# Attention's output squares made by ScalarE instead of GpSimd, in a two-layer kernel

## The chip, the cores and the metric

The kernel runs on one core of one Trainium2 chip. Its engines work side by side, each through its own list of instructions in order, and wait for each other with semaphores: TensorE (PE in the profile; PEld is its weight load), VectorE (DVE), ScalarE (ACT), GpSimd (POOL), and SyncE (SP), which issues transfers. The metric is the device time of one execution in microseconds (us).

## What is computed

Two transformer layers over x of 8 batches x 256 tokens x 128 features, in float32: attention, a small gated network, a recurrent mixer, and a network with eight experts, each added to x. The change touches the first only. Per batch, with 16 heads, DK = 16 and DV = 64:

```
q, k, v = l2norm(x_n @ Wq), l2norm(x_n @ Wk), l2norm(x_n @ Wv)   # per head; x_n: x after layer norm
out = square(relu(q @ k.T)) @ v
n   = norm(out)                      # over the 64 features of a head
out = tanh(n) * out / max(n, eps)
x   = x + out @ Wout
```

## The kernel before

The attention phase works a batch in a slot, and a slot in four quads of four heads. The heads' scores go to two PSUM pairs (`sim`), ScalarE applies Relu (`relu`, L523), VectorE multiplies this with the scores (`square`, L687), and TensorE multiplies the result with v into the bank `av` (`values`, L282). ScalarE copies `av` to `ob` in SBUF (`copy_ob`, L531). This unnormalised output is kept for three batches, since its scale follows later.

That scale needs the norm of the output per head. GpSimd squares `ob` into `osq` (`square_ob`, L886), a quad at a time, 128 partitions x 512. One slot later TensorE sums these squares, with those of q and k of the next batch, by a product with a matrix of ones (`norms`, L246). ScalarE copies the sums (`copy_norms`, L541), TensorE transposes them (L252), VectorE reads them out (`read_norms`, L656 and L659) and sums v's squares (`reduce_v`, L670). GpSimd makes the inverse norms by Newton steps (`inverse_norms`, L895 to L914), ScalarE tanh (L535), and GpSimd the product `f_wide` (`factors`, L924). TensorE transposes this (`transpose_rows`, L297), VectorE copies it (L705), and two transfers through DRAM spread it over the partitions. A slot later VectorE multiplies `ob` with it (L698) and TensorE projects (`output`, L309). The last two batches take a shorter way, through a bf16 copy `fT` (`copy_fT`, L547) and a product on TensorE (L302). L2 norms of v enter as a factor on v itself: `scale_v` (L678), two halves a batch.

The order of the work is written out by hand for every engine, in a function `slot(b)` each; no planner or cost sets it. On ScalarE a slot is: ReLU of the next quad, copy of this quad's output, then three v copies with their squares (L498, L500); the second quad the same, then the copy of the norms and the fourth v copy; the third, then the copy of the transposed x (L489); the fourth, then tanh and the copies of q and k (L511 to L515). While attention ends, ScalarE already takes part in the next phase (L1207, L1227). On TensorE the transpose of `f_wide` is the last work of a slot (of slots 1 to 5), ahead of the next slot's scores (L265). On GpSimd a slot is: two squares, the inverse norms, the factors of the batch before, two squares; ahead of slot 6 stands the preparation of later weights.

Of the kernel before, what the change touches and what calls it, by code (L numbers as in the profile page):

```python
# [10 lines left out]
ALU = mybir.AluOpType  # L11
ACT = mybir.ActivationFunctionType
# [3 lines left out]
BATCH, T = 8, 256  # L16
# [71 lines left out]
QUADS = HEADS // 4  # L88
# [3 lines left out]
def attention_phase(nc, block, x_in, Wq, Wkv, Wout, ident_in, pick_in, sel_in, halves_in, x_res, sem_of, load_next, prepare_next, ahead, wkv):  # L92
# [6 lines left out]
    with ExitStack() as ctx:  # L99
        def sb(name, shape, dt=F32):  # L100
            return ctx.enter_context(nc.sbuf_tensor("at_" + name, shape, dt))
# [32 lines left out]
        ob = [sb(f"ob{i}", [P, PAIRS, T]) for i in range(3)]  # L134
        osq = [sb(f"osq{i}", [P, PAIRS, T]) for i in range(2)]
# [33 lines left out]
        ns_done, ns_copied, nst_done, ns_read = sem("ns_done"), sem("ns_copied"), sem("nst_done"), sem("ns_read")  # L169
# [3 lines left out]
        av_done, ob_ready, osq_ready = sem("av_done"), sem("ob_ready"), sem("osq_ready")  # L173
# [288 lines left out]
        def _(act):  # L462
# [54 lines left out]
            def relu(Q, halves_of=range(2)):  # L517
                for half in halves_of:
                    n = 2 * Q + half
                    if n > 3:  # L520
                        act.wait_ge(av_done, n - 3)
                    act.wait_ge(sim_done, n + 1)
                    nc.scalar.activation(attn[n % 4][:, :, :, :].rearrange("p e j t -> p e (j t)"), sim[half][:, :, :],  # L523
                                         ACT.Relu).then_inc(relu_ready, 1)

            def copy_ob(Q):
                b, n = Q // QUADS, Q % QUADS
                act.wait_ge(av_done, 2 * Q + 2)
                if n == 0 and b > 2:
                    act.wait_ge(out_done, b - 2)  # L530
                nc.scalar.copy(ob[b % 3][:, 2 * n:2 * n + 2, :], av[:, :].rearrange("p (s t) -> p s t", s=2)).then_inc(ob_ready, 1)  # L531

            def tanh(b):
                act.wait_ge(n_ready, b + 1)
                nc.scalar.activation(th[:, :, :], norm[:, :, :], ACT.Tanh).then_inc(tanh_ready, 1)  # L535
# [7 lines left out]
            def copy_fT(b, bank):  # L543
                act.wait_ge(fT_done, b + 1)
                if b > LATE:
                    act.wait_ge(bc_done, 4 * (b - LATE))
                nc.scalar.copy(fT[:, :], bank[:, :].bitcast(BF16)[:, 0:T]).then_inc(fT_ready, 1)  # L547

            def attend(Q):
                if Q + 1 < QUADS * BATCH:  # L550
                    relu(Q + 1)
                copy_ob(Q)

            def slot(b):
                nxt, far = b + 1 <= LAST, b + 2 <= LAST
                attend(4 * b)
                if b - 2 >= LATE:
                    copy_fT(b - 2, m2)
                if nxt:
                    copy_v(b + 1, 0, m0)  # L560
                    copy_v(b + 1, 1, m1)
                    copy_v(b + 1, 2, m2)
                attend(4 * b + 1)
                if b == 1:
                    nc.scalar.preload_act_table_set("exp_and_others")
                copy_norms(b + 2, m1)
                if nxt:
                    copy_v(b + 1, 3, m0)
                attend(4 * b + 2)
                if far:  # L570
                    copy_xT(b + 2, m0)
                if nxt:
                    attend(4 * b + 3)
                if b > 1:
                    tanh(b - 1)
                if far:
                    keep_qk(b + 2, 0, m0)
                    keep_qk(b + 2, 1, m2)
                if b == 1:
                    tanh(0)  # L580
# [30 lines left out]
                slot(b)  # L611
            ahead.normalize_f(act, 0)
            copy_ob(QUADS * BATCH - 1)
            ahead.copy_f(act, 0, xt)
            copy_fT(LAST - 1, m2)
            ahead.silu_of(act, 0, 0, g_bank)
# [4 lines left out]
            ahead.copy_f(act, 1, xt)  # L621
            ahead.silu_of(act, 1, 0, g_bank)
            tanh(LAST)
            ahead.normalize_f(act, 2)
            ahead.silu_of(act, 1, 1, g_bank)
# [9 lines left out]
        def _(dve):  # L635
# [133 lines left out]
            def x_stats(n):  # L769

                first, end = X_GROUPS[n]
                for t in range(first, end):
                    for n, (at, _) in enumerate(X_PARTS):
                        if t == at:
                            dve.wait_ge(x_loaded[n], 16)
                    link.done(v.bn_stats(stats[:, t, :], xr[:, t, :]))
                link.wait()
                for t in range(first, end):
                    last = v.bn_aggr(mv[:, t, :], stats[:, t, :])
                    if t < end - 1:  # L780
                        link.done(last)
                last.then_inc(var_ready, 1)
# [77 lines left out]
        def _(pool):  # L860
            g = nc.gpsimd
# [15 lines left out]
                half = slice(j * 512, (j + 1) * 512)  # L877
                g.tensor_tensor(sq_v[:, 0, half], v_raw[0][:, 0, half], v_raw[0][:, 0, half], ALU.mult).then_inc(osq_ready, 1)

            def square_ob(Q):  # L880
                b, n = Q // QUADS, Q % QUADS
                if n == 0 and b > 1:
                    pool.wait_ge(ns_done, b + 1)
                pool.wait_ge(ob_ready, Q + 1)
                o = ob[b % 3][:, 2 * n:2 * n + 2, :]
                g.tensor_tensor(osq[b % 2][:, 2 * n:2 * n + 2, :], o, o, ALU.mult).then_inc(osq_ready, 1)  # L886

            def inverse_norms(n, out_of, qk_of):

                pool.wait_ge(ns_read, n)  # L890
# [26 lines left out]
            def factors(b):  # L917

                pool.wait_ge(tanh_ready, b + 1)
                if b:  # L920
                    pool.wait_ge(fT_done, b)
                if b < LATE:
                    pool.wait_ge(consts_ready, 4)
                    g.tensor_tensor(f_wide[:, 0:HEADS * TPB].rearrange("p (h t) -> p t h", t=TPB), th[:, :, :], inv_n[:, :, :],  # L924
                                    ALU.mult).then_inc(f_ready, 1)
                    return
                part = [f_parts[:, :, c * HEADS:(c + 1) * HEADS] for c in range(3)]
                link(g.tensor_tensor(f[:, :, :], th[:, :, :], inv_n[:, :, :], ALU.mult))
                link(g.tensor_copy(part[0], f[:, :, :]))
                link(g.tensor_tensor(f_rest[:, :, :], f[:, :, :], part[0], ALU.subtract))  # L930
                link(g.tensor_copy(part[1], f_rest[:, :, :]))
                g.tensor_tensor(part[2], f_rest[:, :, :], part[1], ALU.subtract).then_inc(f_ready, 1)

            def slot(b):
                nxt = b + 1 <= LAST
                square_ob(4 * b)
                square_ob(4 * b + 1)
                inverse_norms(b + 2, b - 1 if b else None, b + 1 if nxt else None)
                if b:
                    factors(b - 1)  # L940
                square_ob(4 * b + 2)
                square_ob(4 * b + 3)

            for j in range(V0_SQUARES):
                square_v0(j)
# [2 lines left out]
            for b in range(BATCH):  # L948
                if b == LAST - 1:
                    prepare_next(pool, nc.gpsimd)  # L950
                slot(b)
# [1400 lines left out]
```

## Time and profile before

| | |
|---|---|
| median of 3 runs | 403.31 us (400.83 to 403.33) |
| profiled execution | 401.43 us, its span 399.6 us |
| TensorE matmul busy | 344.3 us (86%) |
| VectorE busy | 278.4 us (70%) |
| ScalarE busy | 232.9 us (58%) |
| GpSimd busy | 178.0 us (45%) |
| chain that ended last | TensorE 56%, VectorE 23%, ScalarE 11%, GpSimd 1% |
| mean granted TensorE clock | 0.948 of full |

Attention takes about the first 240 us of the span. Busy shares are averages over stages with different limits; the chain is the path of waits followed back from the last instruction. A line of the timeline that says x2 holds two instructions of one kind in a row, with the time from the start of the first to the end of the last. A start can lie slightly ahead of the end of the instruction before it, since an engine begins the next one while the last drains.

### The profile page before, as it was taken

The numbers are of one execution on the slowest core, as the hardware profiler recorded it, in microseconds if no ns is written. First come the engines' busy times: TensorE is split into PE (matmuls) and PEld (weight loads), VectorE is DVE, ScalarE is ACT, GpSimd is POOL, SyncE is SP. The second block draws the span as 40 slices with busy tenths as digits, with TensorE's granted clock in tenths as the row PEclk, the third lists the DMA queues.
The fourth block names the chain that finished last, engine by engine and source line by source line (L and its number), as shares of the span: only waits on it lengthen the run. The fifth ranks groups of instructions, "written<-read, shape, count | busy, mean of one in ns | idle before, by whom it ended". The sixth has DMA issues, their size and how long they took to land.

```text
span 399.6 us, 6819 instructions
## 1 busy us (share of the span) xinstructions
PE 344.3 (86%) x2418; PEld 217.0 (54%) x2418; DVE 278.4 (70%) x646; ACT 232.9 (58%) x419; POOL 178.0 (45%) x320
## 2 busy tenths in 40 slices
PE   7989997999999999998798989797896568999900
PEld 5655554575575756656465755363733343788800
DVE  3787684867959688686976477889877975455514
ACT  3887995749758595783546335959855630344400
POOL 2413728255382744898461402400009104777750
PEclk9999999999999999999999999999987885999985
DMA  8500000401204030040000002910010002255337
GB/s 245 121 2 2 0 2 2 107 2 55 54 3 105 2 93 16 6 105 0 2 2 0 2 1 63 320 62 1 2 57 0 0 2 79 85 160 158 97 113 248
DMA packets 24101, 23.74 MB, mean 59 GB/s; under 512 B 3202, under 2 KB 20291, under 8 KB 23811
## 3 DMA queue, kind: packets, MB, share of 16 engines
q1 hardware_dynamic: 21058, 18.69, 17.2%
q0 software_dynamic: 1376, 2.78, 2.6%
q10 hardware_dynamic: 1632, 1.84, 1.3%
q8 instruction: 19, 0.31, 0.3%
q14 instruction: 16, 0.12, 0.1%
HBM read 17.70 MB, written 5.67 MB: 58 GB/s over the span
## 4 chain that ended last, share of the span: by engine, by line
PE 56%; DVE 23%; ACT 11%; issue 4%; DMA 3%; POOL 1%; POOLq 0%; ACTq 0%; DVEq 0%
PE at_av L282 8%; PE at_misc L231 7%; PE at_misc L309 7%; PE at_sim L265 6%; DVE at_attn L687 5%; PE mo_h L2148 4%; PE mo_y L2166 3%; PE at_misc L246 3%; ACT at_attn L523 2%; DVE at_v_raw L678 2%; DVE at_z L670 2%; DVE at_ob L698 2%; PE mi_yf L1199 1%; PE at_sim L1199 1%; DVE ah_lm_stats L1261 1%
## 5 line engine op out<-in xcount | busy, mean ns | idle before, releaser
L687 DVE TENSOR_TENSOR at_attn<-at_sim,at_attn 128x1024 f32<-128x1024 f32 x64 | 75.4, 1217 | 27.3 <-ACT at_attn L523 26.9
L523 ACT ACTIVATE at_attn<-at_sim 128x1024 f32<-128x1024 f32 x64 | 62.8, 1045 | 39.8 <-PE at_sim L265 39.8
L282 PE MATMUL at_av<-at_attn,at_v_raw 128*64 128x256 f32 x512 | 63.3, 390 | 0.7 <-DVE at_v_raw L678 0.7
L886 POOL TENSOR_TENSOR at_osq<-at_ob 128x512 f32<-128x512 f32 x32 | 39.0, 1229 | 55.1 <-ACT at_ob L531 55.0
L282 PEld LDWEIGHTS at_av<-at_attn,at_v_raw 128*64 128x64 f32 x512 | 34.4, 138 | 26.0 <-issue 9.2
L265 PE MATMUL at_sim<-at_q,at_k 32*128 32x256 f32 x512 | 39.6, 408 | 3.3 <-DVE at_attn L687 2.2
L2205 ACT ACTIVATE mo_hT<-mo_h,mo_b 128x320 f32<-128x320 f32 x32 | 16.3, 527 | 31.5 <-PE mo_h L2148 18.5
L265 PEld LDWEIGHTS at_sim<-at_q,at_k 32*128 32x128 f32 x512 | 24.5, 186 | 16.4 <-DVE at_attn L687 8.4
L309 PE MATMUL at_misc<-at_w_out,at_ob 128*128 128x128 f32 x256 | 30.4, 277 | 1.7 <-DVE at_ob L698 1.7
L231 PE MATMUL at_misc<-at_w_kv,at_xnT 128*128 128x512 f32 x64 | 31.8, 617 | 0.0
L309 PEld LDWEIGHTS at_misc<-at_w_out,at_ob 128*128 128x128 f32 x256 | 29.3, 192 | 3.9 <-issue 3.9
L1452 POOL TENSOR_TENSOR mi_above<-mi_above,mi_number 128x336 f16<-128x336 f16 x2 | 1.5, 748 | 60.3 <-DVE mi_above L1922 60.3
L670 DVE TENSOR_REDUCE at_z<-at_sq_v 128x16 f32<-128x1024 f32 x16 | 19.5, 1216 | 5.6 <-ACT at_sq_v L500 4.2
L498 ACT COPY at_v_raw<-at_misc 128x512 f32<-128x512 f32 x32 | 19.3, 602 | 6.7 <-PE at_misc L231 6.6
L678 DVE TENSOR_TENSOR at_v_raw<-at_v_raw,at_key_factor 128x1024 f32<-128x1024 f32 x16 | 22.1, 1388 | 0.8 <-POOL at_key_factor L906 0.8
L2103 POOL DMA_INDIRECT mo_xe<-mo_rows,ro_source x20 | 19.1, 957 | 7.4 <-issue 5.8
L531 ACT COPY at_ob<-at_av 128x512 f32<-128x512 f32 x32 | 19.7, 614 | 2.1 <-PE at_av L282 2.0
L2122 POOL DMA_INDIRECT mo_answers<-mo_ye,mo_to x18 | 17.9, 997 | 5.5 <-issue 4.6
L500 ACT ACTIVATE at_sq_v<-at_misc 128x512 f32<-128x512 f32 x30 | 18.9, 629 | 0.0
L231 PEld LDWEIGHTS at_misc<-at_w_kv,at_xnT 128*128 128x128 f32 x64 | 10.8, 189 | 13.2 <-issue 12.7
L895 POOL TENSOR_SCALAR at_zx<-at_z 128x128 f32<-128x128 f32 (+2 forms) x9 | 5.7, 631 | 27.1 <-DVE at_z L670 18.4
L2166 PE MATMUL mo_y<-mo_w,mo_hT 128*128 128x128 f32 x128 | 16.5, 281 | 0.0
(316 smaller groups left out, 709.1 us busy)
## 6 DMA issues: line engine op xcount, KB each, us to landing
at_spread_f<-at_f_dram SPq DMA_DIRECT2D x10, 512.0 KB, 5.9
mo_w<-in_L_ffn_w SPq DMA_DIRECT2D x16, 256.0 KB, 3.4
mo_answers<-mo_zero SPq DMA_DIRECT2D x2, 1024.0 KB, 8.0
mo_got<-mo_answers SPq DMA_DIRECT2D x6, 256.0 KB, 4.1
mo_rows<-ro_rows SPq DMA_DIRECT2D x4, 276.0 KB, 2.3
at_w_kv<-in_L_attn_Wkv ACTq DMA_DIRECT2D x1, 640.0 KB, 4.7
x_res<-in_L_attn_tokens SPq DMA_DIRECT2D x2, 256.0 KB, 5.5
at_w_out<-in_L_attn_Wout SPq DMA_DIRECT2D x1, 512.0 KB, 8.3
```

The lines of the kernel that those rows point to most:

```text
L231: mm(bank[:, :], xnT[b % 2][:, t * P:(t + 1) * P], w_v[:, half * 8:(half + 1) * 8, :], start=True, stop=True).then_inc(v_done, 1)
L265: last = mm(sim[h // 2][:, h % 2, j * T:(j + 1) * T], k[b % 2][n % 2][at, n // 2, j * P:(j + 1) * P], q[b % 2][at, n // 2, :], start=True, ...
L282: last = mm(av[e * DV:(e + 1) * DV, half * T:(half + 1) * T], v_raw[b % 2][:, j, h * DV:(h + 1) * DV], attn[(2 * Q + half) % 4][:, e, j, : ...
L309: last = mm(bank[:, t * P:(t + 1) * P], ob[b % 3][:, s, t * P:(t + 1) * P], w_out[:, s, :], start=s == 0, stop=s == PAIRS - 1)
L498: copied = nc.scalar.copy(v_raw[b % 2][:, t, half], bank[:, :])
L523: nc.scalar.activation(attn[n % 4][:, :, :, :].rearrange("p e j t -> p e (j t)"), sim[half][:, :, :], ACT.Relu).then_inc(relu_ready, 1)
L531: nc.scalar.copy(ob[b % 3][:, 2 * n:2 * n + 2, :], av[:, :].rearrange("p (s t) -> p s t", s=2)).then_inc(ob_ready, 1)
L670: v.reduce_sum(z[:, at:at + HEADS], sq_v[:, t, :].rearrange("p (h d) -> p h d", d=DV), AX.X).then_inc(vsum_ready, 1)
L678: v.tensor_tensor(heads, heads, key_factor[b % 2][:, :, own].unsqueeze(3).to_broadcast([P, TPB, HEADS // 2, DV]), ALU.mult).then_inc(v_sca ...
L687: v.tensor_tensor(r, sim[half][:, :, :], r, ALU.mult).then_inc(attn_ready, 1)
L886: g.tensor_tensor(osq[b % 2][:, 2 * n:2 * n + 2, :], o, o, ALU.mult).then_inc(osq_ready, 1)
L2166: done = mm(rows, hT[e % 2][:, k, slot:slot + P], w2[e % W2_RING][:, k, :], start=k == 0, stop=k == KB - 1)
```

## The change

`square_ob` moves from GpSimd's list to ScalarE's. It comes directly behind every `copy_ob`, as an activation Square from `ob` to `osq`, and waits for that copy; its other wait, for the sums that read the same half of `osq` two batches before, stays. GpSimd's slot is left with the inverse norms and the factors. The semaphore is the same, and the sums read the same tiles.

```diff
+            def square_ob(Q):
+                b, n = Q // QUADS, Q % QUADS
+                if n == 0 and b > 1:
+                    act.wait_ge(ns_done, b + 1)
+                act.wait_ge(ob_ready, Q + 1)
+                groups = slice(2 * n, 2 * n + 2)
+                nc.scalar.activation(osq[b % 2][:, groups, :], ob[b % 3][:, groups, :], ACT.Square).then_inc(osq_ready, 1)
...
                 copy_ob(Q)
+                square_ob(Q)
...
             copy_ob(QUADS * BATCH - 1)
+            square_ob(QUADS * BATCH - 1)
             ahead.copy_f(act, 0, xt)
...
-            def square_ob(Q):
-                b, n = Q // QUADS, Q % QUADS
-                if n == 0 and b > 1:
-                    pool.wait_ge(ns_done, b + 1)
-                pool.wait_ge(ob_ready, Q + 1)
-                o = ob[b % 3][:, 2 * n:2 * n + 2, :]
-                g.tensor_tensor(osq[b % 2][:, 2 * n:2 * n + 2, :], o, o, ALU.mult).then_inc(osq_ready, 1)
...
             def slot(b):
                 nxt = b + 1 <= LAST
-                square_ob(4 * b)
-                square_ob(4 * b + 1)
                 inverse_norms(b + 2, b - 1 if b else None, b + 1 if nxt else None)
                 if b:
                     factors(b - 1)
-                square_ob(4 * b + 2)
-                square_ob(4 * b + 3)
```

## Rows read from the trace of the kernel before

**Rows 1.** Page, costliest groups: line, engine, operation, tiles | busy, mean ns | idle before.
```profile
L886 POOL TENSOR_TENSOR at_osq<-at_ob 128x512 f32<-128x512 f32 x32 | 39.0, 1229 | 55.1 <-ACT at_ob L531 55.0
```
**Rows 2.** Chain of waits: start us, length us, work; first and last of five.
```profile
84.69 3.81 PE at_misc L309 x32
...
180.75 3.81 PE at_misc L309 x32
```
**Rows 3.** Timeline of a slot's end, 161 to 167 us: start us, length us, instruction [idle before].
```profile
161.55 1.49 PEld L282 LDWEIGHTS at_av<-at_attn,at_v_raw 128*64 128x64 f32 x16 [0.33 <-issue]
...
163.54 0.59 ACT L531 COPY at_ob<-at_av 128x512 f32<-128x512 f32 x1
164.03 0.23 ACT L535 ACTIVATE at_th<-at_norm 128x32 f32<-128x32 f32 x1
164.39 0.25 POOL L924 TENSOR_TENSOR at_f_wide<-at_th,at_inv_n 128x32 f32<-128x32 f32 x1 [0.51 <-POOL at_inv_n L914]
...
164.60 3.02 POOL L886 TENSOR_TENSOR at_osq<-at_ob 128x512 f32<-128x512 f32 x2
165.04 1.68 DVE L678 TENSOR_TENSOR at_v_raw<-at_v_raw,at_key_factor 128x1024 f32<-128x1024 f32 x1
165.04 0.14 PEld L297 LDWEIGHTS at_misc<-at_ident,at_f_wide 128*128 128x128 f32 x1
...
165.46 0.74 PEld L265 LDWEIGHTS at_sim<-at_q,at_k 32*128 32x128 f32 x16 [0.28 <-DVE at_attn L687]
...
166.77 1.49 PEld L282 LDWEIGHTS at_av<-at_attn,at_v_raw 128*64 128x64 f32 x16 [0.57 <-DVE at_v_raw L678]
```
**Rows 4.** Timeline, ScalarE, near 255 us: L1718 and L1720 each wait for the instruction before.
```profile
254.95 0.63 ACT L1718 ACTIVATE mi_soft<-mi_soft 128x512 f32<-128x512 f32 x1
255.61 0.63 ACT L1720 ACTIVATE mi_soft<-mi_soft 128x512 f32<-128x512 f32 x1
256.15 1.63 ACT L1207 ACTIVATE ah_xf<-x_res,ah_lf_shift,ah_lf_rstd 128x128 f32<-128x128 f32 x4
```
**Rows 5.** Timeline of slot 0, 32 to 35 us.
```profile
32.72 0.67 ACT L531 COPY at_ob<-at_av 128x512 f32<-128x512 f32 x1
...
33.30 0.37 ACT L541 COPY at_squares<-at_misc 128x256 f32<-128x256 f32 x1
...
34.44 0.74 PEld L265 LDWEIGHTS at_sim<-at_q,at_k 32*128 32x128 f32 x16 [0.17 <-DVE at_attn L687]
```
**Rows 6.** Timeline of slot 1, 48 to 54 us, ScalarE.
```profile
48.13 0.65 ACT L498 COPY at_v_raw<-at_misc 128x512 f32<-128x512 f32 x1
...
53.56 1.28 ACT L565 ACT_TABLE_LOAD   x1
```
**Rows 7.** Timeline of the middle of slot 5, 151 to 155 us.
```profile
151.93 0.37 ACT L541 COPY at_squares<-at_misc 128x256 f32<-128x256 f32 x1 [0.78 <-PE at_misc L246]
...
154.07 1.22 DVE L670 TENSOR_REDUCE at_z<-at_sq_v 128x16 f32<-128x1024 f32 x1 [0.42 <-ACT at_sq_v L500]
```
**Rows 8.** Timeline where GpSimd and VectorE meet; two answers by line: duration ns min/median/max.
```profile
65.23 1.24 DVE L678 TENSOR_TENSOR at_v_raw<-at_v_raw,at_key_factor 128x1024 f32<-128x1024 f32 x1 [0.62 <-POOL at_key_factor L906]
65.35 1.23 POOL L913 TENSOR_TENSOR at_norm<-at_z,at_zy 128x32 f32<-128x32 f32 x1
...
189.01 0.24 POOL L930 TENSOR_TENSOR at_f_rest<-at_f,at_f_parts 128x32 f32<-128x32 f32 x1
189.06 1.28 DVE L678 TENSOR_TENSOR at_v_raw<-at_v_raw,at_key_factor 128x1024 f32<-128x1024 f32 x1
...
L678 DVE TENSOR_TENSOR at_v_raw<-at_v_raw,at_key_factor x16: 1214/1313/1680, 22.9 to 193.7; 128x1024 f32<-128x1024 f32 x16
...
L698 DVE TENSOR_TENSOR at_ob<-at_ob,at_spread_f x20: 677/684/778, 80.0 to 179.8; 128x512 f32<-128x512 f32 x20
```
**Rows 9.** Timeline of slot 7 and behind it.
```profile
193.30 0.11 PEld L302 LDWEIGHTS at_misc<-at_fT,at_sel 128*128 128x128 bf16 x2 [0.92 <-ACT at_fT L547]
...
211.01 0.59 ACT L1227 COPY ah_xfT<-at_sim 128x512 f32<-128x512 f32 x1 [0.34 <-PE at_sim L1168]
```

## The prediction

> **What bounds the kernel now.** I read the page first, then the chain of waits, then the timeline of one batch slot. The page's costliest groups show the work that moves: 32 squares on GpSimd, 39.0 us, and 55.1 us in which GpSimd merely waited for them; nothing waits for their end [rows 1]. So 39 us of GpSimd time are not 39 us of the kernel.
>
> In the chain of waits the output projections return at a fixed spacing: first at 84.69, fifth at 180.75, so four slots of 24.01 us [rows 2]. Within such a slot TensorE is nearly always the engine that the chain runs through; it leaves TensorE only for short hand-overs, and those decide what the change is worth. The timeline of a slot's end has the one that matters most [rows 3]: ScalarE copies the output (163.54), makes tanh (164.03), GpSimd makes the product `f_wide` (164.39) and then starts two squares (164.60); VectorE scales v (165.04, 1.68 us instead of 1.21); TensorE transposes `f_wide` (165.04), makes scores (165.46), and waits 0.57 us for VectorE's v before the values (166.77).
>
> **The change, part by part.**
>
> *Removed.* 32 GpSimd squares of 1.04 us. Gain on the path: only what they make others wait. The squares at 164.60 lengthen `scale_v` from 1.21 to 1.68, and this delays the values in four slots: at most 4 x 0.46 = 1.8 us [rows 3]. It is not additional to what follows, since it counts only if TensorE is then ready earlier.
>
> *Added.* One Square per quad on ScalarE, behind a wait on the copy just made. No SBUF-to-SBUF Square of 128x512 is in the trace; the nearest are ScalarE's functions of the same size from SBUF that wait for the instruction before them [rows 4]: 254.95 + 0.63 to 255.61 is a gap of 0.03, the duration is 0.63, and the next one starts 0.54 after 255.61. Today ScalarE's next instruction starts 0.49 behind the copy (163.54 to 164.03) [rows 3]. With the Square it starts 0.59 + 0.03 + 0.54 = 1.16 behind it: 0.67 us more each time that ScalarE is not waiting anyway; 0.72 to 0.75 where the copy is the longer one of a full queue. The bounds are zero (ScalarE was idle there) and that. 32 x 0.67 = 21 us of work, so the question is where it stands in the open.
>
> *Slots 0 and 1.* ScalarE is fed ahead here. In slot 0 the copy at 32.72 is followed at 33.30 by the copy of the norms; the Square makes that 0.66 later, 0.75 with what the first quad's Square leaves. TensorE had 0.4 of slack less than that: its next scores, at 34.44, wait for the transposed norms and come at 34.8, **0.4 us** [rows 5]. In slot 1 ScalarE runs without a gap from the keys to the v copies: 48.13 directly behind the output's copy, the table load at 53.56 directly behind another, then the norms' copy [rows 6]. The Square ahead of q is covered but for 0.09 (q waited for TensorE), those of quads 4 and 5 are open, 0.72 + 0.66. This delays the norms, so the scores and v's sums, with nothing to absorb it: **1.5 us**. The fourth one of the slot adds 0.1 through tanh. Together **2.0 us**.
>
> *The middle of slots 2 to 6.* ScalarE idles 0.78 ahead of the norms' copy, and VectorE 0.42 ahead of v's second reduction, which leads to the output projection [rows 7]. Two Squares before that copy cost 0.2 (left over from the slot's end) + 0.36 + 0.66 = 1.2 in the worst case, 0.78 of it in the wait, and the 0.3 to 0.4 that are left fall into VectorE's 0.42 and the v projection that TensorE has to finish anyway. I take **0** where TensorE is late itself (next part), 0.1 a slot where it is not. The third Square precedes the copy of xT, with several us to spare.
>
> *The end of slots 2 to 5: the step that decides.* Here the Square stands ahead of tanh. `f_wide` starts at 163.54 + 0.59 + 0.03 + 0.54 + 0.23 + 0.13 (tanh's end to `f_wide` now) = 165.06; `scale_v` starts at 165.04, tied to the same ReLUs. They meet. What happens then is in [rows 8]: GpSimd's product of the same shape at 65.35, 0.12 behind a `scale_v` (65.23), took 1.23 instead of 0.25 and ended 0.11 behind it; one at 189.01, 0.05 ahead of a `scale_v`, took 0.24. So the later of the two waits for the whole of the earlier. Who wins a level start: VectorE's two-input product takes 0.68 for 512 elements and 1.21 for 1024, so 1.07 is streaming and at most 0.14 lies outside, at both ends together. Blocked GpSimd outlives `scale_v` by 0.11 with 0.25 of its own, so 0.14 is GpSimd's way to the data plus `scale_v`'s tail. GpSimd's way to the data is therefore no shorter than VectorE's, and it must start first to win. At 0.02 behind it loses. Then `f_wide` ends at 165.04 + 1.21 + 0.11 = 166.36, the transpose starts at 166.42, the scores 0.14 (its own weight load) to 0.42 (as now) later, and the values 0.74 + 0.33 behind these [rows 3]: 167.63 to 167.91 instead of 166.77, so 0.86 to 1.14. The row stands nearer to the upper end, since TensorE waits for nothing in those 0.42 that this would spare. I take **1.1 us a slot, 4.3 us** for four slots (`f_wide` is made five times, the first time late enough to miss `scale_v`). Queued behind this wait on TensorE is everything: scores, values, v projection. Its delay gives ScalarE 1 us, which covers the other Squares of the slot.
>
> The Trainium skill, page "SBUF — State Buffer", section "Who interferes with whom", says that VectorE instructions with two SBUF inputs and GpSimd's reads exclude each other for a whole instruction, and that the order of issue decides who blocks; by this rule too `f_wide` waits if it is second, about 1.1 us a slot, and if it is first the sum loses that term. The trace agrees (1.23 against 0.25 at 65.35).
>
> *Slots 6 and 7, and behind.* In slot 6 the factors are late too but TensorE needs them only a slot half later: 0. In slot 7 the Square stands between the output's copy and that of `fT`, for which TensorE already waits 0.92 at 193.30 ahead of its next scores [rows 9]: **0.7 us**, all in the open. The last Square precedes a copy (211.01) that had waited 0.34 for TensorE, so **0.2 us**. GpSimd's preparation of the later weights starts some us earlier; nothing waits for it, 0.
>
> **Sum:** 2.0 + 4.3 + 0.7 + 0.2 = 7.2 us. The profiled execution took 401.43, so 408.6. The median of the runs is 403.31, 1.9 above it; on that, 410.5. The runs lie in two groups (400.8 and 403.3); I forecast between, **409.5 us**.
>
> **The rivals.**
>
> *GpSimd gets to the data first.* If the next ScalarE instruction follows the Square a few hundredths sooner, or if a level start goes the other way, `f_wide` ends at 165.3, the transpose is 0.34 late, `scale_v` ends 0.3 earlier than now, and the values come at 166.87, 0.1 late. Sum 2.0 + 0.4 + 0.7 + 0.2 = 3.3: 404.7 on the profiled execution, 406.6 on the median, within 1%. For it: the gap is 0.02 us and copied from another shape. Against: the bound above. Chance 0.26.
>
> *The Squares hide and VectorE's relief shows: not slower.* Place: `scale_v` at 165.04, 1.21 instead of 1.68; price -0.46 in four slots, -1.8: 399.6 to 401.5. It decides if ScalarE's Squares cost less than the waits beside them: if the transpose of `f_wide` and the wait for `fT` stay within 0.1 of now. Against it: ScalarE has no idle time in slots 0 and 1 and TensorE waits for it at 193.30. Chance 0.06.
>
> *More than forecast.* The new gaps on TensorE, or a Square that brings table loads (1.28 each [rows 6]; Square already runs from the loaded tables, so I doubt it), lead to 413 and more. Chance 0.06. The forecast keeps 0.62.
>
> **How the numbers follow.** The range goes from the first rival's lower value to the forecast's with both upper ends (4 x 1.14, the higher base): 404.5 to 412. About 1% is what a measurement tells from no change. Slower by over 1%: forecast, the last rival, and a few hundredths of the first, 0.68. Within 1%: 0.29. Faster: 0.03.
>
> **What will show it.** After the change: (1) GpSimd's busy time 39 us less, ScalarE's about 20 more; (2) spacing of the output projections 25.1 instead of 24.01 (24.1 in the first rival, 23.6 in the second); (3) the `f_wide` product 1.3 us long instead of 0.25 in four slots, and `scale_v` 1.21; (4) the norms' copy of slot 1 1.9 us later; (5) the wait of TensorE for `fT` in slot 7 1.6 instead of 0.92. I am wrong if `f_wide` stays at 0.25, or if the first two slots end on time.

## The result, and the profile after

The change makes the kernel slower by about 1.2%: median of 5 runs 407.97 us (407.50 to 409.24) against 403.31 (400.83 to 403.43), ratio 1.0125 with a 95% interval of 1.0085 to 1.0164. Timed again later it was 409.73 against 403.22, ratio 1.0161 (1.0115 to 1.0207). A ratio leaves out executions over 1.5% slower than the fastest of their kernel, while a median is of all, so here and below the two can differ. The profiled execution took 407.63 us, its span 405.4, against 401.43 and 399.6.

Of these 6.2 us, 5.8 lie in the span and 0.4 outside it. The part outside is steady: time less span is 1.75 to 1.88 us in every execution of the kernel before and of each version below that keeps some Squares on GpSimd, and 2.20 to 2.32 in every execution of those that keep none. The forecast had no term for it, and its cause stays open.

The page after the change. The squares stand with ScalarE, and GpSimd is busy for 143.3 us instead of 178.0. That is 34.7 less and not the 39.0 of the squares, since a GpSimd instruction that waits for VectorE counts as busy. GpSimd's share of the chain of waits has risen from 1% to 6%. Only 1.3 points of that are the change's doing, four pieces of `f_wide` of 1.33 us; most of the rest, some 15 us from 358 us on, lies in the network with experts, where the chain of the kernel before runs mostly through TensorE, and says nothing of the change.

```profile
PE 346.2 (85%) x2418; PEld 217.3 (54%) x2418; DVE 275.0 (68%) x646; ACT 251.4 (62%) x451; POOL 143.3 (35%) x288
...
PE 52%; DVE 17%; ACT 12%; issue 7%; POOL 6%; DMA 4%; POOLq 0%; ACTq 0%; DVEq 0%
...
L539 ACT ACTIVATE at_osq<-at_ob 128x512 f32<-128x512 f32 x32 | 20.2, 631 | 1.4
```

The chain of waits after the change (start us, length us, work), with the first and the fifth output projection, which answer to [rows 2], and between them one of the four places where the chain now runs through `f_wide`. The spacing is (184.66 - 84.68) / 4 = 25.00 us instead of 24.02: 3.9 us for four slots.

```profile
84.68 3.81 PE at_misc L309 x32
...
92.99 1.33 POOL at_f_wide L926
...
184.66 3.81 PE at_misc L309 x32
```

The end of slot 5 in the timeline, which answers to [rows 3]:

```profile
166.48 0.59 ACT L531 COPY at_ob<-at_av 128x512 f32<-128x512 f32 x1
...
167.09 0.63 ACT L539 ACTIVATE at_osq<-at_ob 128x512 f32<-128x512 f32 x1
167.63 0.21 ACT L543 ACTIVATE at_th<-at_norm 128x32 f32<-128x32 f32 x1
...
167.97 1.32 POOL L926 TENSOR_TENSOR at_f_wide<-at_th,at_inv_n 128x32 f32<-128x32 f32 x1 [1.15 <-issue]
167.98 1.22 DVE L688 TENSOR_TENSOR at_v_raw<-at_v_raw,at_key_factor 128x1024 f32<-128x1024 f32 x1
...
169.35 0.14 PEld L297 LDWEIGHTS at_misc<-at_ident,at_f_wide 128*128 128x128 f32 x1 [1.40 <-POOL at_f_wide L926]
...
169.61 0.74 PEld L265 LDWEIGHTS at_sim<-at_q,at_k 32*128 32x128 f32 x16
...
170.69 1.49 PEld L282 LDWEIGHTS at_av<-at_attn,at_v_raw 128*64 128x64 f32 x16 [0.33 <-issue]
```

Read it down. The Square starts 0.03 behind the end of the copy and tanh 0.54 behind the Square's start. `f_wide` and `scale_v` start within 0.01 us of each other. `scale_v` takes its undisturbed 1.22 us, `f_wide` 1.32 instead of 0.25, and it ends 0.1 behind `scale_v`. TensorE's weight load for the transpose has waited 1.40 us for it. Nothing on ScalarE waits here.

TensorE's clock has to be taken out before stages are compared. Stretches of both traces (length, busy time and number of instructions by engine, then the granted clock), first of the kernel before:

```profile
68.30:71.70 3.40, 3.40 (x26) 1.93 (x22) 0.82 (x2) 1.79 (x2) 1.38 (x2) 0.50 0.08 25
```

and of the kernel after:

```profile
194.50:198.00 3.50, 3.50 (x18) 1.52 (x14) 3.47 (x10) 1.68 (x3) 0.78 (x4) 0.51 0.00 0
```

The granted clock is 0.50, the lower of its two levels (1.2 GHz), for 3.4 us in either (0.51 over the slightly longer second stretch), but in different places: before, behind the stall at `f_wide` of slot 1; after, in slot 7. Each fall costs about 1.5 us where it lies (values of 16 matmuls in 3.43 us instead of 1.95). In a second profile of the changed kernel it lay at 205 us. So the fall near 68 us did not return with the change, and another came later; the two cancel nearly in the total and would mislead in a comparison of one stage.

With that, where the 5.8 us of span went, by the position of the same instruction in both traces:

| stretch | forecast | measured |
|---|---|---|
| slots 0 and 1 | +2.0 | +1.6; it is 1.9 if one allows for attention's own start, 0.24 earlier |
| clock fall of slot 2, gone | not forecast | -1.6 |
| `f_wide` behind `scale_v`, slots 2 to 5 | +4.3 | +3.9 |
| slot 7, copy of `fT` | +0.7 | +0.7 |
| clock fall in slot 7, new | not forecast | +1.4 |
| GpSimd's square near 207 us gone | not seen | -0.8 |
| last Square of the phase | +0.2 | +0.4 |
| the rest of the span | 0 | +0.2 |

The last row is small by chance: behind attention the distance between the two traces swings between 4.6 and 6.2 us, as stretches at the lower clock fall in one trace or the other.

### The profile page after: what moved, and what is told of

Read it like the earlier page. It is cut to its first block, busy times and chain, and to the rows that moved or that the text cites. A ratio compares the mean times of both kernels' runs of the same rounds, so it can differ in the third digit from the quotient of the medians.

```text
span 405.4 us, 6818 instructions
## 1 busy us (share of the span) xinstructions
PE 346.2 (85%) x2418; PEld 217.3 (54%) x2418; DVE 275.0 (68%) x646; ACT 251.4 (62%) x451; POOL 143.3 (35%) x288
## 4 chain that ended last, share of the span: by engine, by line
PE 52%; DVE 17%; ACT 12%; issue 7%; POOL 6%; DMA 4%; POOLq 0%; ACTq 0%; DVEq 0%
PE at_av L282 8%; PE at_misc L309 7%; PE at_sim L265 7%; PE at_misc L231 7%; ACT at_attn L523 3%; POOL mo_answers L2120 3%; DVE at_attn L697 2%; PE at_misc L246 2%; DVE at_z L680 2%; PE mo_y L2164 2%; DVE at_ob L708 2%; POOL at_f_wide L926 1%; PE mi_yf L1197 1%; PE at_sim L1197 1%; DVE ah_lm_stats L1259 1%
## 5 line engine op out<-in xcount | busy, mean ns | idle before, releaser
L265 PE MATMUL at_sim<-at_q,at_k 32*128 32x256 f32 x512 | 38.7, 401 | 3.3 <-DVE at_attn L697 2.2
L539 ACT ACTIVATE at_osq<-at_ob 128x512 f32<-128x512 f32 x32 | 20.2, 631 | 1.4
L688 DVE TENSOR_TENSOR at_v_raw<-at_v_raw,at_key_factor 128x1024 f32<-128x1024 f32 x16 | 19.5, 1226 | 0.5 <-POOL at_key_factor L908 0.5
L500 ACT ACTIVATE at_sq_v<-at_misc 128x512 f32<-128x512 f32 x30 | 18.5, 617 | 0.0
```

The lines of the kernel that those rows point to most:

```text
L265: last = mm(sim[h // 2][:, h % 2, j * T:(j + 1) * T], k[b % 2][n % 2][at, n // 2, j * P:(j + 1) * P], q[b % 2][at, n // 2, :], start=True, ...
L539: nc.scalar.activation(osq[b % 2][:, groups, :], ob[b % 3][:, groups, :], ACT.Square).then_inc(osq_ready, 1)
L688: v.tensor_tensor(heads, heads, key_factor[b % 2][:, :, own].unsqueeze(3).to_broadcast([P, TPB, HEADS // 2, DV]), ALU.mult).then_inc(v_sca ...
```

## The experiments

Two theories stood against each other. **The meeting:** what costs is that the Square delays tanh by 0.6 us, which brings a 0.25 us GpSimd instruction level with a long VectorE instruction that reads two operands from SBUF. **The load:** what costs is 20 us of added work on ScalarE.

### Tanh first

```diff
                 copy_ob(Q)
-                square_ob(Q)
+                if Q % QUADS < 3 or Q < 2 * QUADS:
+                    square_ob(Q)
...
                 if b > 1:
                     tanh(b - 1)
+                if nxt and b > 1:
+                    square_ob(4 * b + 3)
```

> The changed kernel, but in slots 2 to 6 ScalarE makes tanh first and the fourth quad's Square behind it. All 32 Squares stay on ScalarE. My theory (the Square ahead of tanh brings f_wide level with scale_v, and GpSimd waits for VectorE): f_wide is back at 0.25 us in all four slots, 0.65 ahead of scale_v, scale_v stays 1.21, and the output projections return every 23.8 to 24.1 us instead of 24.98; about 3.9 us less than the changed kernel, 404. Rival (it is the 0.67 us of each Square on ScalarE that lengthens the slots): nothing is taken off ScalarE, so the spacing stays within 0.2 of 24.98 and the time at 408.

The chain of waits of this version has the projections 23.93 us apart ((156.56 - 84.78) / 3):

```profile
84.78 3.81 PE at_misc L309 x32
...
156.56 3.81 PE at_misc L309 x32
```

and its answer on `f_wide` (duration ns min/median/max) has no long one left:

```profile
L929 POOL TENSOR_TENSOR at_f_wide<-at_th,at_inv_n x5: 252/252/260, 69.2 to 164.2; 128x32 f32<-128x32 f32 x5
```

All 32 Squares are still on ScalarE. The load theory falls for these slots, and the meeting accounts for all of the 0.98 us a slot. (The fourth spacing is 24.02: in slot 5 `scale_v` meets GpSimd's preparation of later weights and takes 1.47.) The total was not that clear: 406.57 us, ratio 1.0089 (1.0032 to 1.0145), on a chip on which executions of the kernel before scattered from 399.7 to 408.2. So I timed it again, beside the changed kernel on one chip.

> The changed kernel itself, unchanged, again, beside the version with tanh first on the same chip, since single executions scatter by several us on some chips. Expected: 1.0 to 1.6% over before, as the first time (1.25%).

> The version with tanh ahead of the fourth Square again, timed beside the changed kernel. By the traces its last attention projection starts 3.9 us earlier than the changed kernel's. If nothing behind it gives this back, the median is 3 to 5 us under the changed kernel's; if TensorE's clock behind the attention phase settles the total, less than 2 us.

Changed 409.73 us, tanh first 405.42: 4.3 us less, where the trace has 3.9. Against before the ratios are 1.0161 (1.0115 to 1.0207) and 1.0055 (1.0018 to 1.0091). The stage's gain arrives in the total; two swapped operations are worth 1% here. This rests on the medians, of 6 and 12 executions. The single profiled ones don't show it: with tanh first the last attention projection starts 3.9 us earlier in the first pair and 2.3 in the second (which has one more clock fall in attention), but both leads are used up by 301 us, where that version has stretches at the lower clock near 260 and 295 us that the changed kernel's two profiles lack.

### Tanh late, and nothing added

The same meeting, brought about in the kernel before without any Square on ScalarE:

```diff
                 if s == 0:
                     nc.scalar.copy(q[b % 2][:, :, :], two)
+                    if b > 3:
+                        tanh(b - 3)
...
-                if b > 1:
+                if b > 1 and not far:
                     tanh(b - 1)
```

> The kernel before, with its squares on GpSimd, and one thing moved: in slots 2 to 5 tanh comes behind ScalarE's copy of q instead of ahead of it. ScalarE does no more than before. My theory: tanh starts about 1 us later, f_wide then falls into scale_v, is 0.9 to 1.2 us long, and the projections return every 24.9 to 25.1 us: about 3.9 us slower than before, 407. Rival (ScalarE's added work is the cause): with no work added, spacing stays at 24.0 to 24.1 and the time within 1 us of before.

```profile
168.06 1.22 DVE L680 TENSOR_TENSOR at_v_raw<-at_v_raw,at_key_factor 128x1024 f32<-128x1024 f32 x1
168.09 0.23 ACT L537 ACTIVATE at_th<-at_norm 128x32 f32<-128x32 f32 x1
168.46 0.93 POOL L926 TENSOR_TENSOR at_f_wide<-at_th,at_inv_n 128x32 f32<-128x32 f32 x1 [1.53 <-issue]
...
169.44 0.14 PEld L297 LDWEIGHTS at_misc<-at_ident,at_f_wide 128*128 128x128 f32 x1 [1.41 <-POOL at_f_wide L926]
```

That is the timeline of slot 5. `f_wide` starts 0.40 into `scale_v` and takes 0.93 us, so it ends 0.1 behind `scale_v` as in the changed kernel. The spacing is 25.00 us ((159.75 - 84.75) / 3), the same as with the change. It took 409.31 us, ratio 1.014 (1.0019 to 1.0261). How late `f_wide` falls into `scale_v` does not matter, since the end is set by `scale_v`: a meeting costs the same at 0.00 and at 0.40. The forecast of 25.0 holds, and the load theory, which had 24.0 to 24.1 here, falls a second time.

### How small a lead decides

```diff
+                if n == 3 and 1 < b < LAST:
+                    nc.scalar.activation(flat_out[:, 0:CUT], flat_in[:, 0:CUT], ACT.Square).then_inc(osq_part, 1)
...
                 if b > 1:
                     tanh(b - 1)
+                if nxt and b > 1:
+                    square_rest(b)
```

> The changed kernel, but in slots 2 to 6 the fourth quad's Square is cut: 448 of its 512 columns ahead of tanh, the other 64 behind it. The same work and one instruction more. f_wide should start some 0.05 us earlier than in the changed kernel, 0.05 ahead of scale_v. My theory, that the one that starts first has the way to SBUF: f_wide 0.25 us long in all four slots, scale_v lengthened by about 0.1, spacing 24.1 to 24.3 instead of 24.98, 3 to 3.5 us less in all. Rival (the delay is in proportion to ScalarE's work ahead of tanh): 0.05 earlier makes every slot 0.05 shorter, spacing 24.9.

With 448 columns (a single execution), the timeline of slot 5:

```profile
166.94 0.25 POOL L940 TENSOR_TENSOR at_f_wide<-at_th,at_inv_n 128x32 f32<-128x32 f32 x1 [1.07 <-issue]
167.00 1.28 DVE L702 TENSOR_TENSOR at_v_raw<-at_v_raw,at_key_factor 128x1024 f32<-128x1024 f32 x1
```

A start 0.055 earlier makes `f_wide` 1.07 shorter, lengthens `scale_v` by 0.06, and the spacing is 24.13 us ((158.69 - 86.29) / 3). In proportion it would have been 24.95.

> As the cut at 448 columns, with 480 ahead of tanh and 32 behind: f_wide should start about 0.03 ahead of scale_v (the cut at 448 gave 0.055, the whole Square 0.003 ahead or 0.002 behind). If whoever starts first has the way, f_wide is 0.25 long and the spacing 24.1 to 24.2. If GpSimd needs a lead of more than 0.03 (its way to the data being longer than VectorE's), f_wide is 1.3 long and the spacing 25.0. I expect the first; nothing between the two.

480 columns: leads of 0.026 to 0.029 us in the four slots, `f_wide` 0.25 us long in all of them, `scale_v` 1.31, spacing 24.13.

> 496 columns ahead of tanh and 16 behind: f_wide 0.015 to 0.02 ahead of scale_v. The same two outcomes, and I expect the second with a chance of one half, since a lead of 0.003 was lost in the changed kernel. A spacing in between would show that the two engines share the way instead of shutting each other out.

496 columns: the leads differ by a few nanoseconds from slot to slot, and the outcome with them. Slots 2 and 4 in the timeline:

```profile
93.28 1.34 POOL L940 TENSOR_TENSOR at_f_wide<-at_th,at_inv_n 128x32 f32<-128x32 f32 x1 [1.16 <-issue]
93.29 1.22 DVE L702 TENSOR_TENSOR at_v_raw<-at_v_raw,at_key_factor 128x1024 f32<-128x1024 f32 x1
...
143.27 0.25 POOL L940 TENSOR_TENSOR at_f_wide<-at_th,at_inv_n 128x32 f32<-128x32 f32 x1 [1.15 <-issue]
143.28 1.31 DVE L702 TENSOR_TENSOR at_v_raw<-at_v_raw,at_key_factor 128x1024 f32<-128x1024 f32 x1
```

The four leads are 13, 10, 16 and 11 ns; GpSimd wins the one at 16 and loses the others, and the spacings that follow are 25.00, 25.00, 24.13 and 25.00. There is nothing between the two outcomes. This agrees with the Trainium skill, page "SBUF — State Buffer", section "Who interferes with whom": the later one is blocked until the other has finished. What that page calls the order of issue is, for this pair and by these starts, a lead of GpSimd between 13 and 16 ns.

### Slots 0 and 1

```diff
+        ON_POOL = [Q for Q in range(QUADS * BATCH) if Q < 2 * QUADS]
...
             def square_ob(Q):
+                if Q in ON_POOL:
+                    return
```

This is ScalarE's function; GpSimd has the same for the quads of the list, in the old places and with a semaphore of its own.

> The changed kernel with the squares of the first two batches (8 quads) made by GpSimd as before; the other 24 stay on ScalarE. My theory (in slots 0 and 1 ScalarE has no gap, so each Square is in the open): the norms' copy of slot 1 is back at 54.9 instead of 56.4, and slot 1 ends 1.6 us earlier; slots 2 to 5 stay at 24.98. If TensorE's clock did nothing else, 1.6 us less than the changed kernel. But the changed kernel did not show the clock fall of 68 us that the kernel before had; if the fall comes back with the earlier timing, it costs 1.6 and the time is the same as the changed kernel's. Rival (the Squares there are covered): slot 1 ends within 0.3 of the changed kernel.

ScalarE's timeline around the table load in slot 1, first of the changed kernel:

```profile
54.45 0.63 ACT L539 ACTIVATE at_osq<-at_ob 128x512 f32<-128x512 f32 x1
55.10 1.28 ACT L574 ACT_TABLE_LOAD   x1
56.39 0.37 ACT L549 COPY at_squares<-at_misc 128x256 f32<-128x256 f32 x1
```

then of this version:

```profile
53.62 1.28 ACT L581 ACT_TABLE_LOAD   x1
54.92 0.37 ACT L556 COPY at_squares<-at_misc 128x256 f32<-128x256 f32 x1
```

The norms' copy is back at 54.9 and slot 1 ends 1.56 earlier (`f_wide` at 67.50 instead of 69.06). The clock fall at 68.3 us is back too, at the place where the kernel before had it, and takes 1.6 us, so the projection of slot 2 starts at 84.76, as in the changed kernel. The fall at 194.6 us is there as well. The total is 407.89, ratio 1.0152 (1.0028 to 1.0275), not to be told from the changed kernel's. Here the load theory is right: where ScalarE has no gap, each Square is in the open. Both halves of the expectation held, but that an earlier slot and the fall go together rests on single profiles; with tanh first, the fall was at 70 us in one profile and absent there in another.

### Slot 7

```diff
                 copy_ob(Q)
+                if Q == QUADS * LAST:
+                    copy_fT(LAST - 2, m2)
                 square_ob(Q)
```

> The changed kernel, but in slot 7 the copy of fT comes ahead of the first quad's Square. My theory: TensorE's wait for fT ahead of the scores is back at 0.9 from 1.6 us, so the copy of fT starts 0.5 behind the output's copy instead of 1.2 and slot 7's scores 0.7 earlier; slots 0 to 6 are those of the changed kernel (25.0 us each). Rival (TensorE waits for something else there, VectorE's scores for one): the wait for fT shrinks and another of the same length takes its place, the scores come as late as in the changed kernel.

The timeline of the changed kernel in slot 7, which answers to the first of [rows 9]:

```profile
197.71 0.59 ACT L531 COPY at_ob<-at_av 128x512 f32<-128x512 f32 x1 [1.82 <-PE at_av L282]
198.39 0.63 ACT L539 ACTIVATE at_osq<-at_ob 128x512 f32<-128x512 f32 x1
198.93 0.35 ACT L555 COPY at_fT<-at_misc 128x256 bf16<-128x256 bf16 x1
199.33 0.11 PEld L302 LDWEIGHTS at_misc<-at_fT,at_sel 128*128 128x128 bf16 x2 [1.60 <-ACT at_fT L555]
```

and of this version:

```profile
199.57 0.58 ACT L531 COPY at_ob<-at_av 128x512 f32<-128x512 f32 x1 [0.35 <-PE at_av L282]
200.06 0.38 ACT L555 COPY at_fT<-at_misc 128x256 bf16<-128x256 bf16 x1
200.32 0.64 ACT L539 ACTIVATE at_osq<-at_ob 128x512 f32<-128x512 f32 x1
200.49 0.11 PEld L302 LDWEIGHTS at_misc<-at_fT,at_sel 128*128 128x128 bf16 x2 [0.92 <-ACT at_fT L555]
```

TensorE's wait is 1.60 with the Square first and 0.92 with it second, and the scores follow directly in both. The 0.7 us is shown, and from the fifth projection to the sixth it is 22.88 us, against 22.94 before. (This is a single execution, of 408.27 us. It had clock falls at 8 and at 73 us, so it says nothing about totals.)

### All three moves, and a version shared by place

> Three moves at once on the changed kernel: tanh ahead of the fourth quad's Square (slots 2 to 6), the squares of the first two batches and the very last one on GpSimd, and the copy of fT ahead of the Square in slot 7. 23 Squares stay on ScalarE. My theory: the terms add up. Norms' copy of slot 1 at 54.9; projections every 23.93 us; slot 7 and the tail as before or 0.8 better, since GpSimd's square that held a short VectorE instruction for 0.8 us near 207 in the kernel before is gone. Start of the last attention projection: 244.9 (changed kernel) less 3.9 + 0.7 + 0 to 1.6 (as TensorE's clock falls or not), about 239 to 240.3, against 239.3 before. Total within 1% of before, so equal for the measurement. If ScalarE's load itself counted, it would stay 2 to 4 us slower.

The projections come 23.92 us apart ((156.31 - 84.55) / 3), and the last one of the phase starts at 238.1, against 239.3 before and 244.9 after. Median 400.25 us against 402.20, ratio 0.9944 (0.9911 to 0.9977): a little faster than the kernel before, where I had expected no difference. 23 of the 32 Squares are on ScalarE.

For the version shared by place, the third Square moves behind the copy of the transposed x, and the first two of a batch go back to GpSimd:

```diff
+        ON_POOL = [Q for Q in range(QUADS * BATCH) if Q < 2 * QUADS or Q % QUADS < 2 or Q == QUADS * BATCH - 1]
...
                 if far:
                     copy_xT(b + 2, m0)
+                if 1 < b < LAST:
+                    square_ob(4 * b + 2)
```

> The squares shared by place: GpSimd makes those of the first two quads of every batch (and all of batches 0 and 1, and the last), ScalarE the third behind the copy of the transposed x, where it has 4 to 5 us free, and the fourth behind tanh. 11 Squares of 32 on ScalarE. Neither GpSimd's squares nor f_wide meet the scale_v that TensorE waits for, and nothing is added on ScalarE ahead of the norms' copy. Theory: the projections return every 23.75 to 23.85 us, under the 24.02 of before and the 23.93 of the version with tanh first; 1 us less over four slots and 0.8 less near 207, so 1 to 2 us faster than before (0.4%), which these runs can barely tell. Rival (the relief of scale_v is worth nothing since TensorE is the bound): 24.0.

Its chain of waits:

```profile
86.16 3.81 PE at_misc L314 x32
...
157.49 3.81 PE at_misc L314 x32
```

23.78 us a slot, as forecast, 0.24 under before. Median 401.57 against 402.20, ratio 0.9948 (0.9909 to 0.9987). Its slots are 0.14 shorter than those of the version with three moves, but the two intervals overlap nearly wholly; which is better, these runs don't tell. Both beat the kernel before by about 0.5% by the ratios. For the shared version that is weaker than it looks: its median over all 12 executions is only 0.16% lower.

The 0.24 a slot is what the relief of `scale_v` (1.68 to 1.22) is worth: half of its 0.46, since the scores ahead of the values then set the end. With tanh first but all Squares on ScalarE it is 0.09: the values come 0.24 earlier there too, but 0.15 is lost again at the transpose of the norms (L252), ahead of which ScalarE has made the slot's first two Squares.

## Why the prediction was right, point by point

**The step that decides** was right in mechanism, place and sign: `f_wide` meets `scale_v` and loses. The reckoned start was 0.02 behind; it was level, between 3 ns ahead and 5 ns behind in both profiles of the changed kernel. The bound, that GpSimd must start first to win, was what carried the forecast, and it was right: leads of up to 13 ns lost, which a rule of who starts first would have got wrong. That the case fell on this side was also luck. The reckoned 0.02 comes out of a sum of six numbers rounded to 0.01, two of them taken from other instructions, and `f_wide` was 16 ns of lead away from the other outcome; the sum could not resolve that, and the chance of 0.26 for the rival says so. The size was 0.98 a slot instead of 1.1: the scores follow the transpose's weight load by 0.26, not by 0.42 as in [rows 3]. I had taken the upper part of 0.14 to 0.42 with the reason that TensorE waits for nothing in those 0.42, and that reason was wrong.

**Slots 0 and 1**: 1.9 of 2.0. The norms' copy of slot 1 came at 56.39, 1.5 later instead of 1.9; attention's own start was 0.24 earlier (its 31st matmul at 12.12 instead of 12.36). The experiment on it gives 1.6 for both slots.

**The middle of the slots** at 0 was right: the norms' copy comes 20.19 behind the projection (104.87 - 84.68) instead of 19.21 ([rows 7] for slot 5), which is the 0.98 of the slot's start and nothing more. Where TensorE is not late, the forecast had 0.1 a slot, and the version with tanh first shows 0.15.

**Slot 7** was right at 0.7, and the last Square at 0.2 was 0.4.

**What was missed.** First, a gain of 0.8 us: VectorE's short instruction at 206.95 in the kernel before,

```profile
206.95 0.96 DVE L76 SCALAR_TENSOR_TENSOR ah_lf_a<-ah_lf_rstd 128x8 f32<-128x8 f32 x1
```

took 0.96 instead of 0.17 since a GpSimd square had started 0.10 ahead of it at 206.85. It stood on the path, and the prediction had looked for such meetings at `scale_v` only. Second, the clock: the forecast treated its falls as fixed. They wander, within a kernel as well, and each moves a stage by 1.5 us. Third, the 0.4 us outside the span.

**The cost of a Square** itself, taken from functions of the same size, was right: 0.03 gap (0.09 in six of the 32), 0.63 length (0.629 to 0.632 for all 32), next start 0.54 later in 24 of them. The first sign, that GpSimd would be busy 39 us less and ScalarE 20 more, came out as 34.7 and 18.5.

**The total.** On the profiled execution the sum gave 408.6 and 407.63 was measured. Of the forecast terms those measured come to 3.9 + 1.9 + 0.7 + 0.4 = 6.9 against 7.2; the missed gain, the earlier start, the clock and the 0.2 of the rest make the 5.8 of the span. The median 407.97 lies 1.5 under the 409.5 forecast between the two bases. By the medians the change cost 4.7 us, and 6.5 when timed again, against 7.2. The upper end of the range, 412, is not what the prediction derives it from: with 4 x 1.14 and the higher base its terms give 410.8.

The rival in which GpSimd gets to the data first (406.6 on the median) was 16 ns away: the cut at 480 columns is that rival made real, with 24.13 us a slot against the 24.1 it gave. The rival in which the Squares hide and the relief shows was wrong for this placement; its price, -0.46 a slot, turned out at -0.24 where it could show.

## What to carry to other kernels

When work is moved off GpSimd, look at what the receiving engine does next for GpSimd: a 0.25 us instruction that comes 0.6 us later can fall behind a 1.2 us VectorE instruction with two SBUF operands, and whoever waits for it pays nearly the whole of the other (0.98 us here). List the starts of GpSimd's short instructions against those of VectorE's two-operand ones ahead of and after the move; a crossing is a step of a microsecond, not a slope. And give the small operation that another engine waits for its place ahead of the bulk work that nobody waits for yet.

## What the runs showed of the hardware

- GpSimd's 128x32 factor product (`f_wide`, and `f` in its place in slot 6) met `scale_v` closely in seven profiles. It won in all 11 meetings in which it led by 16 ns or more (5 at 55 to 56 ns, 5 at 26 to 29, 1 at 16), and lost in all 24 in which it led by 13 ns or less (4 with the cut at 496 columns; 20 with the whole Square ahead of tanh, between 3 ns ahead and 5 ns behind, in four profiles).
- This bound is not one for every pair. GpSimd's `mi_slot_base` (L1441 in the kernel before), which reads one operand from SBUF, led VectorE's product of two SBUF operands into `mi_past` (L1847) by 12 to 17 ns in seven of the profiles, three times by 17, and took 1.29 us each time: it lost. In the changed kernel's profile, with no such product beginning beside it, it took 0.20. These runs don't show what sets the bound of a pair.
- The loser ends 0.11 us behind the winner's end wherever it fell into it, at 0.00 or at 0.40 (1.32 and 0.93 us long).
- If GpSimd wins by little, VectorE pays what is left of the short instruction less some 0.14: `scale_v` 1.28 with a lead of 0.055, 1.31 with 0.027, instead of 1.22.
- The lower clock level appeared at places that differ between executions of the same program: 194.5 and 205.4 us in two profiles of the changed kernel, whose spans were both 405.4.
- The device time exceeded the span by 1.75 to 1.88 us in programs with Squares on GpSimd and by 2.20 to 2.32 in those without.
